# Block pairs in a mixed order, all denominators on GpSimd, and a second bank for part of the value products

**Profile.** One profiled execution on the slowest core, in us unless ns is written; L12 is line 12 of the kernel. 1 busy time (PEld: TensorE's weight loads), 2 busy tenths in 40 slices (PEclk: granted clock), 3 DMA queues, 4 the chain that ended last, 5 costly groups with the idle time before them and its releaser, 6 DMA issues.

```text
span 3269.8 us, 155211 instructions
## 1 busy us (share of the span) xinstructions
PE 2899.8 (89%) x67324; PEld 1905.3 (58%) x67324; DVE 2453.0 (75%) x8607; ACT 1884.5 (58%) x2133; POOL 1464.7 (45%) x2621
## 2 busy tenths in 40 slices
PE   5789998989999998899999899899899989864998
PEld 3656666666665665666666566566666656622333
DVE  3878788778788787878878878787787887826444
ACT  5455665666675665566566566556666656543222
POOL 2545544643753654464374365446437436500000
PEclk8899999999999999999999999999999999976999
DMA  3001001101100100110110110011011011020000
GB/s 111 4 24 45 30 18 45 45 3 45 45 20 28 45 30 18 45 35 14 45 45 10 38 45 24 25 45 36 12 45 45 10 38 36 24 82 0 7 10 10
DMA packets 54544, 105.00 MB, mean 32 GB/s; under 512 B 6768, under 2 KB 34800, under 8 KB 53920
## 3 DMA queue, kind: packets, MB, share of 16 engines
q1 hardware_dynamic: 50464, 82.98, 7.4%
q10 hardware_dynamic: 3456, 12.58, 1.4%
HBM read 66.18 MB, written 29.36 MB: 29 GB/s over the span
## 4 chain that ended last, share of the span: by engine, by line
PE 55%; DVE 26%; ACT 10%; issue 8%; POOL 1%; DMA 1%; SPq 0%; DVEq 0%; POOLq 0%; ACTq 0%
PE acc L662 19%; PE ring L621 12%; DVE red L1042 10%; PE ring L573 5%; DVE red L1110 4%; ACT score L864 4%; PE red L567 3%; DVE score L1082 2%; PE ring L584 2%; PE acc L749 2%; PE ring L738 2%; PE ring L739 2%; PE acc L601 1%; ACT L767 1%; PE ring L513 1%
## 5 line engine op out<-in xcount | busy, mean ns | idle before, releaser
L1289 POOL TENSOR_TENSOR q_t<-q_t,score 128x32 f32<-128x32 f32 (+5 forms) x2304 | 998.8, 434 | 180.5
L621 PE MATMUL ring<-big 32*32 32x64 f32 (+5 forms) x26688 | 870.2, 283 | 105.8 <-ACT score L864 65.9
L662 PEld LDWEIGHTS acc<-score,big 32*32 32x32 f32 x37440 | 774.8, 135 | 303.1 <-issue 247.5
L662 PE MATMUL acc<-score,big 32*32 32x128 f32 (+6 forms) x37440 | 904.3, 248 | 43.0 <-issue 40.9
L1042 DVE TENSOR_TENSOR red<-red,score 128x32 f32<-128x32 f32 (+5 forms) x2520 | 759.5, 301 | 156.0 <-ACT score L864 84.6
L621 PEld LDWEIGHTS ring<-big 32*32 32x32 f32 x26688 | 631.0, 135 | 364.8 <-issue 313.0
L864 ACT ACTIVATE score<-ring 128x1024 f32<-128x1024 f32 (+3 forms) x456 | 420.0, 938 | 494.6 <-PE ring L621 494.3
L1082 DVE TENSOR_TENSOR score<-ring,score 128x64 f32<-128x64 f32 (+6 forms) x3312 | 662.5, 274 | 0.8
L884 ACT ACTIVATE score<-score 128x1024 f32<-128x1024 f32 (+3 forms) x456 | 430.3, 969 | 274.5 <-DVE score L1082 264.4
L1274 POOL TENSOR_TENSOR n_t<-big,n_t 128x1024 f32<-128x1024 f32 x24 | 56.9, 2371 | 943.1 <-ACT n_t L879 943.1
L1264 POOL TENSOR_TENSOR big<-big 128x512 f32<-128x512 f32 x240 | 301.8, 1258 | 267.5 <-DMA v_scratch<-big 250.6
(11 more groups left out here) (194 smaller groups left out, 2853.3 us busy)
## 6 DMA issues: line engine op xcount, KB each, us to landing
wb_s<-in_wb SPq DMA_DIRECT2D x24, 581.0 KB, 4.8
h_in<-h_scratch SPq DMA_DIRECT2D x24, 512.0 KB, 3.6
v_scratch<-big SPq DMA_DIRECT2D x24, 512.0 KB, 2.7
big<-v_scratch SPq DMA_DIRECT2D x384, 32.0 KB
res<-h_scratch SPq DMA_DIRECT2D x24, 512.0 KB, 3.6
h_scratch<-att ACTq DMA_DIRECT2D x24, 512.0 KB, 3.3
wa_s<-in_wa SPq DMA_DIRECT2D x24, 193.5 KB, 2.4
score<-in_x_t SPq DMA_DIRECT2D x8, 512.0 KB, 6.2
```

The costliest lines, as they stand in the source:

```text
L621: last = mm(view_block(dst[p, c:c + n], rs), kd[p, :, j], view_queries(qry[p, :], rs), start=True, stop=True)
L662: last = mm(view_queries(acc[p, :], rs), vd[p, :, j], view_block(score[p, col + off:col + off + n], rs), start=(j == 0), stop=(j == LAST_H ...
L1289: P.tensor_tensor(r, r, s, ALU.add).then_inc(s_den, 1)
```

**Old kernel.**

| what | before |
|---|---|
| device time, median of 3 runs | 3269.25 us |
| the profiled execution's own time | 3271.56 us |
| its span, first to last instruction | 3269.8 us |
| TensorE (PE) busy | 2899.8 us (89%) |
| VectorE (DVE) busy | 2453.0 us (75%) |
| ScalarE (ACT) busy | 1884.5 us (58%) |
| GpSimd (POOL) busy | 1464.7 us (45%) |
| mean granted TensorE clock, as a share of full speed | 0.962 |
| chain that ended last, share by engine | PE 55%, DVE 26%, ACT 10%, issue 8% |

**Computes.**

```python
smask = (i[:, None] & i[None, :]) == 0              # 1024 x 1024
def layer(h, p):
    q, k, v = h @ wq + bq, h @ wk + bk, h @ wv + bv   # split in 16 heads
    scores = einsum('bhqd,bhkd->bhqk', q, k) / sqrt(8) * smask
    a = softmax(scores)          # a masked score counts as 0, not as minus infinity
    att = einsum('bhqk,bhkd->bhqd', a, v) @ wo + bo
    h = ln(h + att, g1, be1)
    ff = gelu(h @ w1 + b1) @ w2 + b2
    return ln(h + ff, g2, be2)
```

**Modification.** Each low block j is followed by its partner j + 64, and the 63 pairs behind the pair of block 0 come in a fixed mixed order (MIX), not low before high. A pair's columns are three equal rows (lower queries, upper queries, lower queries), so that one instruction shifts, or sums the denominators of, all three (trios, view_rows, view_trio); the shift and the denominators have three rows for it. GpSimd sums all denominators; VectorE sums none. The value products of the 32 low blocks with bit 5 set go to a PSUM bank of their own (side_sums) without a split by the top bit, and VectorE adds that bank in at the end. The maxima use one running result instead of two. The denominator products and the steps of the first norm and residual come two units later, the second feed-forward sum and its norm later too. The first norm's 1/std is written to SBUF by ScalarE, and GpSimd multiplies by it. The upper half's transposes come behind up00 and up01.

```diff
+MIX = [32, 21, 53, 31, 63, 15, 23, 22, 26, 44, 56, 17, 39, 48, 51, 40, 52, 50, 3, 49, 38, 5, 13, 10, 60, 9, 58, 36, 35, 41,
+       6, 42, 25, 33, 19, 20, 54, 34, 46, 18, 28, 12, 61, 24, 7, 14, 11, 47, 2, 37, 62, 4, 55, 57, 27, 16, 29, 59, 30, 8,
+       45, 43, 1]
...
 def placement():
-    out, col = [], 0
-    for js in (range(BLOCKS // 2), range(BLOCKS // 2, BLOCKS)):
-        col = (col + HALF - 1) // HALF * HALF
-        for j in packing(js):
-            out.append((j, col, block_cols(j)))
-            col += block_cols(j)
+    half = BLOCKS // 2
+    assert sorted(MIX) == list(range(1, half))
+    out, col = [(0, 0, block_cols(0)), (half, block_cols(0), block_cols(half))], 3 * HALF
+    for j in MIX:
+        n = block_cols(j)
+        while n > HALF - col % HALF or n // 2 > HALF - (col + n) % HALF:
+            col += HALF - col % HALF
+        out += [(j, col, n), (j + half, col + n, n // 2)]
+        col += n + n // 2
     return out, col
 PLACE, SCORE_COLS = placement()
 UNIT = 2 * HALF
...
+def trios(j):
+    def runs(held):
+        out = []
+        for k in range(BITS - 2, -1, -1):
+            kind = "fix" if (j >> k & 1 or k in held) else "free"
+            val = held.get(k, 0)
+            if out and out[-1][0] == kind and kind == "free":
+                out[-1][1] += 1
+            elif out and out[-1][0] == kind:
+                out[-1] = [kind, out[-1][1] + 1, out[-1][2] * 2 + val]
+            else:
+                out.append([kind, 1, val])
+        return out
+    def split(held):
+        rs = runs(held)
+        strides = sum(r[0] == "free" for r in rs) - (rs[-1][0] == "free") + (rs[0][0] != "free")
+        if strides <= 2:
+            off = sum(LO << sum(1 for q in range(k) if not j >> q & 1) for k, v in held.items() if v)
+            yield off, LO << sum(r[1] for r in rs if r[0] == "free"), rs
+            return
+        top = max(k for k in range(BITS - 1) if not j >> k & 1 and k not in held)
+        yield from split({**held, top: 0})
+        yield from split({**held, top: 1})
+    yield from split({})
...
+def view_rows(ap, rs):
+    if rs[0][0] == "free":
+        wide = [["free", 0, 0]] + rs[1:]
+        names = [f"r{q}" for q in range(len(rs))]
+        sizes = {f"r{q}": (3 << r[1] if q == 0 else 1 << r[1]) for q, r in enumerate(rs)}
+        index = [slice(None) if r[0] == "free" else r[2] for r in wide]
+    else:
+        names = ["c"] + [f"r{q}" for q in range(len(rs))]
+        sizes = {"c": 3, **{f"r{q}": 1 << r[1] for q, r in enumerate(rs)}}
+        index = [slice(None)] + [slice(None) if r[0] == "free" else r[2] for r in rs]
+    v = ap.rearrange("p (" + " ".join(names) + " l) -> p " + " ".join(names) + " l", l=LO, **sizes)
+    return v[tuple([slice(None)] + index + [slice(None)])]
+def view_trio(ap, row, off, n, rs):
+    free = [(f"r{q}", 1 << r[1]) for q, r in enumerate(rs) if r[0] == "free"]
+    if rs[0][0] == "free":
+        free[0] = (free[0][0], 3 * free[0][1])
+        names = " ".join(k for k, _ in free)
+        return ap.rearrange(f"p ({names} l) -> p {names} l", l=LO, **dict(free))
+    part = ap.rearrange("p (c n) -> p c n", c=3)[:, :, off:off + n]
+    names = " ".join(k for k, _ in free)
+    return part.rearrange(f"p c ({names} l) -> p c {names} l", l=LO, **dict(free))
...
+def side_bank(j):
+    if j < BLOCKS // 2 and j >> 5 & 1:
+        return j & 31
+    return None
+SIDE = [j for j in PV_ORDER if side_bank(j) is not None]
+MAIN = [j for j in PV_ORDER if side_bank(j) is None]
+MAIN_LOW = [j for j in MAIN if j < BLOCKS // 2]
...
+        shift3 = ring.rearrange("p a n -> p (a n)")[:, 0:3 * HALF]
+        score = sb("score", [128, SUNITS * UNIT])
         h_in = sb("h_in", [128, SEQ])
-        q_t = sb("q_t", [128, SEQ])
+        den3 = sb("den3", [128, 3 * HALF])
+        q_t = den3[:, 0:SEQ]
...
-        SMALL = 32
-        LOWP = [p for p in MAXP if p[1] < GAP[1] or p[3] <= SMALL]
-        HIGHP = [p for p in MAXP if p[1] >= GAP[1] and p[3] > SMALL]
-        LOW_READ, HIGH_READ = ([sum(q <= u for q, *_ in part) if any(q == u for q, *_ in part) else 0
-                                for u in range(SUNITS)] for part in (LOWP, HIGHP))
-        MASK_AFTER = 13
-        UPPER_MASKED = sum(u <= MASK_AFTER for u, *_ in MAXP) + 2
-        DEN_AFTER, SPREAD_AFTER = 0, 2
-        REC_AFTER, NORM_ATT_AFTER = 0, 2
-        PE_SLOT = {4: ["project0"], 6: ["mean0"], 8: ["var0"]}
-        DVE_SLOT = {4: ["add_att"], 6: ["centre0"], 8: ["norm0"]}
-        ACT_SLOT = {6: ["square0"], 8: ["log0", "rstd0"], 9: ["affine0"]}
+        MAX_STEPS = NMAX + 2
+        START_OF = {j: col for j, col, _ in PLACE}
+        PAIRS = [(START_OF[j], n // 2, off, k, rs) for j, _, n in PLACE if 0 < j < BLOCKS // 2 for off, k, rs in trios(j)]
+        FIRST_UNITS = [(0, 0), (1, 1)]
+        PAIR_UNITS = FIRST_UNITS + [(c // UNIT, max(col for j, col, _ in PLACE if col < c + 3 * r) // UNIT)
+                                    for c, r, _, _, _ in PAIRS]
+        NDEN = len(PAIR_UNITS) + 1
+        DEN_READ = [1 + max(k for k, (a, z) in enumerate(PAIR_UNITS) if a <= u <= z) for u in range(SUNITS)]
+        SHIFTED_AFTER = {k: [u for u in range(SUNITS) if DEN_READ[u] == k + 1] for k in range(len(PAIR_UNITS))}
+        UPPER_MASKED = NMAX + 1
+        DEN_AFTER, SPREAD_AFTER = 2, 4
+        REC_AFTER, NORM_ATT_AFTER = 2, 4
+        PE_SLOT = {6: ["project0"], 8: ["mean0"], 10: ["var0"]}
+        DVE_SLOT = {6: ["add_att"], 8: ["centre0"], 10: []}
+        ACT_SLOT = {8: ["square0"], 10: ["log0", "rstd0"], 11: ["affine0"]}
         PE_EXP_SLOT = {1: ["up10"], 3: ["up11"], 5: ["down1"], 7: ["mean2"], 9: ["var2"]}
-        ACT_EXP_SLOT = {3: ["gelu10"], 6: ["gelu11"], 11: ["square2"], 13: ["log2", "rstd2"], 16: ["affine2"]}
-        DVE_EXP_SLOT = {1: ["add_ffn0"], 8: ["add_ffn1"], 11: ["centre2"], 15: ["norm2"]}
+        ACT_EXP_SLOT = {3: ["gelu10"], 6: ["gelu11"], 12: ["square2"], 14: ["log2", "rstd2"], 16: ["affine2"]}
+        DVE_EXP_SLOT = {1: ["add_ffn0"], 13: ["add_ffn1"], 15: ["centre2"], 17: ["norm2"]}
         ETOK_AFTER, KEV_AFTER = 2, 17
         K_AFTER, Q_AFTER, V_AFTER = 12, 14, 16
-        NORM_BANKS = {0: acc, 2: ring[:, 1, :]}
-        UP_BANKS = ((acc, ring[:, 1, :]), (red, red))
-        DOWN_BANKS = (ring[:, 1, 0:HALF], ring[:, 1, HALF:UNIT])
+        DENSE = (ring[:, 1, HALF:UNIT], red[:, HALF:SEQ])
+        NORM_BANKS = {0: (acc[:, 0:HALF], acc[:, HALF:SEQ]), 2: DENSE}
+        UP_BANKS = (((acc[:, 0:HALF], acc[:, HALF:SEQ]), (ring[:, 1, 0:HALF], ring[:, 1, HALF:UNIT])), (DENSE, DENSE))
+        DOWN_BANKS = DENSE
+        side_sums = red[:, 0:HALF]
...
+                        pe.wait_ge(s_lin, i * ITER_LN + 3)
...
             def den_by_token(i):
-                pe.wait_ge(s_den, i * len(LOWP) + len(LOWP))
-                pe.wait_ge(s_dend, i * (len(HIGHP) + 1) + len(HIGHP) + 1)
+                pe.wait_ge(s_den, i * NDEN + NDEN)
...
-                pe.wait_ge(s_max, it * MAX_STEPS + UPPER_MASKED)
-                pe.wait_ge(s_free, ONE + it * SUNITS + SUNITS - 1)
-                for cols in TILE_COLS[4:]:
-                    last = nc.tensor.transpose(ring[:, 0, cols], q_t[:, cols], ident[:])
-                last.then_inc(s_rtr, 1)
                 if with_tail:
                     tail(it - 1, "up00")
                 pe.wait_ge(s_free, ONE + it * SUNITS + SUNITS)
                 if with_tail:
                     tail(it - 1, "up01")
+                pe.wait_ge(s_max, it * MAX_STEPS + UPPER_MASKED)
+                for cols in TILE_COLS[4:]:
+                    last = nc.tensor.transpose(ring[:, 0, cols], q_t[:, cols], ident[:])
+                last.then_inc(s_rtr, 1)
                 pe.wait_ge(s_max, it * MAX_STEPS + MAX_STEPS)
...
+                pe.wait_ge(s_e0, it + 1)
                 for u in range(SUNITS):
                     pe.wait_ge(s_exp, it * SUNITS + u + 1)
                     pe.sem_inc(s_past, 1)
                     for j, col, nj in ORDER[u]:
+                        apart = side_bank(j)
+                        if apart is not None:
+                            for off, n, rs in pieces(apart, nj, nbits=BITS - 1):
+                                for p in DIAGONAL:
+                                    last = mm(view_queries(side_sums[p, :], rs), vd[p, :, j],
+                                              view_block(score[p, col + off:col + off + n], rs),
+                                              start=(j == SIDE[0]), stop=(j == SIDE[-1]), skip_group_check=True)
+                            continue
                         for top in (0, 1):
                             for off, n, rs in pieces(j, nj, fixed_top=top):
                                 for p in DIAGONAL:
                                     last = mm(view_queries(acc[p, :], rs), vd[p, :, j],
                                               view_block(score[p, col + off:col + off + n], rs),
```

(205 more changed lines are left out.)

17 lines of the change are left out of this document (7 added, 10 removed).

**Predicted.** TensorE was taken to bound both stages of each iteration. Terms of -4.1, -1.5 and +1 gave -4.6 us per iteration, times 24 about -110 us, less a little for stalls behind GpSimd's norm: 3165 us, range 3100 to 3250.

**Outcome.** The edit cost 5.8% of the run time.

| what | before | after |
|---|---|---|
| device time, median of 4 runs | 3267.80 us | 3458.66 us (3457.49 to 3461.21) |
| ratio to before, 95% interval | | 1.0578 (1.0563 to 1.0593) |
| the profiled execution's own time | 3271.56 us | 3457.49 us |
| its span | 3269.8 us | 3454.6 us |
| mean granted TensorE clock | 0.962 | 0.925 |

What follows compares the result with a forecast made beforehand.

Steps and rivals of the forecast that it cites:

- one dependent chain of maxima: VectorE's maxima without their second accumulator: estimated 45 us against 39.3 us, partly in idle time, partly offset by the moved norm.
- the last maximum comes 1 us later: VectorE's maxima, with the even mix: the last one 1 us later, counted as +1 us per iteration.
- The value stage: TensorE's value products and the idle time at their end: 4.1 us and 1.5 us saved per iteration.
- The merged matmuls: Value products of the 32 low blocks with bit 5 set: from 13.0 to 8.9 us, 4.1 us saved on TensorE.
- a wait for the keys: End of the value stage: TensorE idle 1.98 us for the key evacuation behind VectorE's shifts; 1.5 us counted as saved.
- GpSimd's denominators: GpSimd takes all denominators: 57 us, ending a few us before the denominator products; no stall, but a thin margin.
- The strongest way to the other side: Chain of maxima or GpSimd's denominators delays each iteration 6 us more than counted: about 3305 us; chance of slower overall 0.17.
- The 122.5 us per iteration: Starting point for the loop: each of 24 iterations takes about 122.5 us, a score-product and a value-product stage.

**Why the prediction was wrong.**

The forecast was 3165 us, faster by 3%; measured was 3458.66 us, slower by 5.8%.

**The main cause: the maxima lost their second running result, and VectorE's chain of them now ends the score stage.** A maximum on the same result starts 0.267 us behind the one ahead (64 columns), one on the other result 0.134 us; 62 of 138 maxima per iteration had alternated. In the changed kernel the last maximum comes 61.33 us after the start of the score products, before 53.31 us, and the first value product 71.81 us, before 61.56. Putting one running result into the kernel before, and nothing else, made it 3459.16 us against 3268.76; giving the changed kernel a second result from unit 6 on brought it from 3458.66 to 3297.80 us, so 161 of the 191 us came back with it.

**The step that failed: one dependent chain of maxima would fit partly into VectorE's idle time, so that "the last maximum comes 1 us later".** It came 8.0 us later. The length of the chain was estimated nearly right, 45 us: in the first iteration of the changed kernel, where no other steps stand between, the last 135 maxima ran from 69.11 to 113.60 us, 44.5 us:

```profile
69.11 40.91 DVE L1093 TENSOR_TENSOR red<-red,score 128x256 f32<-128x256 f32 x126 [2.21 <-ACT score L920]
110.49 3.11 DVE L1093 TENSOR_TENSOR red<-red,score 128x256 f32<-128x256 f32 x9 [0.47 <-DVE red L1093]
```

Its growth was not: it was taken against 39.3 us, the busy time on both results, which counts overlapped time twice, so 5.7 us; 62 distances that are 0.13 us longer make 8 us, and in that first iteration the maxima end at 113.60 us instead of 105.60. And VectorE's idle time lay elsewhere. In the kernel before it was 8.4 us per iteration in the 55 us from the start of the score products, 7.3 of it in the first 40; the alternating pieces began at 41.2 us, with 1.1 us of idle time left, and TensorE next waits for the last of them. In the kernel before with one result, the last copy of scores came no later (51.19 us against 51.25) but the last maximum 6.9 us later: next to nothing was taken up. Another wait of the changed kernel is not settled: in the iteration from 1297 us VectorE came to the reciprocals 4.2 us after the denominator products were there, and TensorE stood 3.58 us for their transposes (48.3 us over the run, before 2.1). With a second result from unit 6 on it still stood 37.7 us, so this is hardly part of the 161 us; whether the chain in the first units or the later place of the step makes it is open.

**What the prediction did not count: the clock.** TensorE stood idle for the last maxima (108.9 us over the run, before the transposes that need them; in the kernel before 6.9), and the granted clock then fell to half, 1.2 GHz, for 8.36 us per iteration between the stages, before 0.17 us. The feed-forward products there took 4.99 us instead of 3.60 (means), and from the last maximum to the first value product it took 10.5 us instead of 8.25.

**The value stage: right in sign, half the size.** Forecast were 5.6 us saved; it went from 55.81 to 53.05 us. The merged matmuls saved 248 instructions per iteration, but priced as 23.3 ns each they were too dear: that was the mean of a stretch of mixed sizes, and instructions of 16 to 64 columns were followed by the next after 14 to 18 ns (means). Added up from each value product's start to TensorE's next start, the value products went from 38.3 to 35.8 us, 2.5 us saved instead of 4.1. The other 1.5 us, a wait for the keys, was read from one iteration, where it was 1.98 us; this row of the kernel before shows 3.5 us ("issue") for all 24 together (the rest of its idle time is a DMA at the start):

```profile
L584 PE MATMUL ring<-h_in,wa_s 128*128 128x512 f32 x284 | 145.9, 637 | 23.0 <-DMA h_in<-h_scratch 19.5 <-issue 3.5
```

**GpSimd's denominators: right in the loop, wrong behind it.** 57 us were estimated, 58.3 us passed from the start of the value stage to their end, 1.8 us before the denominator products began (means of the 3rd to the 22nd iteration, in which there was no stall): the margin was as thin as forecast. With half of them left out the iterations were no shorter (124.81 us against 124.68), so they do not hold the loop up, although GpSimd has the largest share of the chain that ended last. Behind the last iteration no score products cover them: TensorE stood 11.14 us for them there, and with half left out the kernel took 3446.52 us, 12 us less. The forecast had no term for this.

**The strongest way to the other side was named rightly** (the chain of maxima delays each iteration by 6 us more, about 3305 us), but as the unlikely case. It happened, and with the clock and the half-sized gain it was larger: an iteration took 7.46 us more than before, where 4.6 us less were forecast. The 122.5 us per iteration that the forecast began with were those of one long iteration; the mean before is 117.22 us, and the sum does not use it.

**What stays open.** With the second result back from unit 6 on, 30 us remain, and with them the 12 us behind the loop, where GpSimd ends late. Per iteration the value stage gives 2.7 us, and the way to the first value product takes 3.8 us more than before, 1.9 of it by the last copy of scores. Taking the reciprocals one unit earlier, to test whether VectorE's queue is the reason, made it 48 us slower: VectorE then stood for denominator products that TensorE had not yet reached (86.7 us over the run, 17.8 without this edit). So what the later steps and what the order of the units cost inside the loop is not told apart.

**What to carry to other kernels.**

Count a chain of dependent instructions by the distance of starts, on the same and on another result, not by durations: here the durations were equal and the distance twice as long. Ask at which end of the stage an engine's idle time lies before letting it take up more work; and where TensorE waits for the last step of a stage, add what the work behind it costs at half clock. A wait or a time seen in one iteration should be looked up in the totals before it is multiplied. Follow work that is hidden in the loop to its end: behind the last iteration nothing may cover it.

**What the runs showed of the hardware.**

**A maximum whose running result lies in SBUF can take nearly seven times as long while GpSimd works.** In the run with the second result in SBUF for all units, a 64-column maximum with both inputs in SBUF took 0.216 us with GpSimd idle (mean of 378) and 1.478 us when it started with a GpSimd instruction under way (mean of 78, up to 2.48 us); with the running result in PSUM it took 0.228 and 0.226 us. Moving the second result behind GpSimd's prefix sums brought 55 us (3353.15 to 3297.80). The Trainium skill, "SBUF — State Buffer", section "Who interferes with whom", says that a VectorE instruction with two SBUF inputs contends with a GpSimd instruction that reads SBUF, and that one with at most one SBUF input, outside the two-port modes, does not; the trace agrees, with the numbers above (the GpSimd instructions under way all read SBUF).

**VectorE starts a following maximum before the one ahead has ended, unless it waits for its result.** Two 64-column maxima of 0.22 us each start 0.134 us apart on two results. The Trainium skill, "VectorE: DVE Perf Modes", section "The DRAIN you can't avoid", says that the next instruction does not start until the pipeline is empty, but that one that is not held back starts earlier, and that in its row of eight copies a semaphore after each cost nothing extra. The trace agrees with the earlier start. On the semaphore it differs: a maximum that waits for the one ahead starts 0.267 us behind it instead of 0.134, and the measurement decides.
